# Graph network with four layers: destination strips of 20 in place of 25, and one matmul of 500 columns for a tile's pair counts

### What does this kernel compute?

```python
src = randint(0, 3125, 100000); dst = randint(0, 3125, 100000)
order = argsort(dst); src, dst = src[order], dst[order]

# layer 0: by relation
hr = einsum('nd,rdo->rno', x, weight)            # 8 relations
agg = segment_sum(hr[edge_type, src], dst)
x = layernorm(x + relu(agg + x @ self_loop_weight + bias))
# layer 1: mean of messages
h = leaky_relu(concat([x[src], edge_attr]) @ W1.T)   # 80 wide
mean_nbr = segment_sum(h, dst) / maximum(deg, 1)
x = layernorm(x + leaky_relu(concat([x, mean_nbr]) @ W2.T + b2))
# layer 2: attention, layer 3: sum of neighbours
msg = h[src] * softmax_weight(src, dst)          # summed over dst
agg = segment_sum(x[src], dst)
```

### What does the change do?

The strip of destinations becomes VW = 20 nodes; the number of high digits of a source, until now the same constant, becomes HI = 25 of its own and keeps the low digit at 125 values. A key has 25 x 20 = 500 values, and the pair counts of a tile are one matmul of 500 columns within one PSUM bank, in place of one of 500 and one of 125 columns. The relation one-hots and sums have 8 x 20 = 160 columns (before 200), the products of an iteration 80 (before 100), the one-hots of the message pass 20 (before 25). The comparison of the keys has 501 elements (before 626), the matrix of counts 25 rows of 3145 (before 3150). The dense passes keep 25 matmuls per window.

```diff
-VW = 25
-SB = N // VW
+VW = 20
+HI = 25
+SB = N // HI
 NPAD = N + VW
 VISITS = N // VW + 1
-KEYS = VW * VW
+KEYS = HI * VW
...
-        cnt = counts[0:SB, 0:VW * NPAD].rearrange("p (h d) -> p h d", h=VW)
+        cnt = counts[0:SB, 0:HI * NPAD].rearrange("p (h d) -> p h d", h=HI)
...
-        pair_bank = [flat(t)[0:SB, 512 - (KEYS - SB):512 + SB] for t in (p0, p1)]
+        pair_bank = [t[0:SB, 0, 0:KEYS] for t in (p0, p1)]
...
                 def count_pairs(par):
                     bank = pair_bank[par]
                     for k in range(T):
-                        pe.matmul(bank[:, 0:KEYS - SB], lohot[:, par, k, 0:SB],
-                                  keyhot[:, par, k, 0:KEYS - SB], start=(k == 0), stop=(k == T - 1))
-                        pe.matmul(bank[:, KEYS - SB:KEYS], lohot[:, par, k, 0:SB],
-                                  keyhot[:, par, k, KEYS - SB:KEYS], start=(k == 0), stop=(k == T - 1))
+                        pe.matmul(bank, lohot[:, par, k, 0:SB], keyhot[:, par, k, 0:KEYS], start=(k == 0), stop=(k == T - 1))
...
-                for h in range(VW):
+                for h in range(HI):
                     last = pe.matmul(dense_bank[l][j][:, 0:wide], cbf[cbf_slot[j]][:, h, :],
-                                     parts[l][:, h, 0:wide], start=(h == 0), stop=(h == VW - 1))
+                                     parts[l][:, h, 0:wide], start=(h == 0), stop=(h == HI - 1))
```

More of the change, by code:

```diff
@@ L132, in resgnn @@
         x = xfull[0:WIN, :, :]
-        early = sb("early", [P, (NW * F + NPAD) * 4 + 64], U8)
+        early = sb("early", [P, (NW * F + NPAD) * 4 + 84], U8)
         base = carve(early, WIN, 0, NW * F, F32).rearrange("p (w f) -> p w f", w=NW)
@@ L168, in resgnn @@
         parg = carve(turns, P, at, SLOTS * 3 * T, F32).rearrange("p (b a k) -> p b a k", b=SLOTS, a=3)
-        cbf = [carve(turns, SB, n * 2 * VW * WIN, VW * WIN, BF16).rearrange("p (h d) -> p h d", h=VW) for n in range(3)]
-        cbf += [carve(buf, SB, at, VW * WIN, BF16).rearrange("p (h d) -> p h d", h=VW)
+        cbf = [carve(turns, SB, n * 2 * HI * WIN, HI * WIN, BF16).rearrange("p (h d) -> p h d", h=HI) for n in range(3)]
+        cbf += [carve(buf, SB, at, HI * WIN, BF16).rearrange("p (h d) -> p h d", h=HI)
                 for buf, at in ((early, NW * 3 * TABW[3] * 2), (indices, 0))]
@@ L194, in resgnn @@
         left = carve(indices, WIN, 2 * NG * T * 4, CH * (F + HEADS), F32).rearrange("p (j f) -> p j f", j=CH)
-        own = carve(turns, WIN, 2 * 2 * VW * WIN, CH * F, F32).rearrange("p (j f) -> p j f", j=CH)
+        own = carve(turns, WIN, 2 * 2 * HI * WIN, CH * F, F32).rearrange("p (j f) -> p j f", j=CH)
         f5 = CH * F * 4
```

### What does the profiler show before the change?

One profiled execution on the slowest core, in us unless ns is written; L12 is line 12 of the kernel. 1 busy time (PEld: TensorE's weight loads), 2 busy tenths in 40 slices (PEclk: granted clock), 3 DMA queues, 4 the chain that ended last, 5 costly groups with the idle time before them and its releaser, 6 DMA issues.

```text
span 2165.6 us, 54538 instructions
## 1 busy us (share of the span) xinstructions
PE 1828.9 (84%) x14440; PEld 1477.7 (68%) x14441; DVE 1570.5 (73%) x4357; ACT 1099.0 (51%) x2585; POOL 1366.1 (63%) x1395
## 2 busy tenths in 40 slices
PE   3888888888888888886799999999999997599697
PEld 1655565555565656654688888888888886477486
DVE  7676666776676666674599999999999996445356
ACT  6777777777777777772122222222222223555352
POOL 6677777777777777772677777777777772311011
PEclk9999999999999999995799999999999997599798
DMA  7333333333333333331233333333333330000000
GB/s 227 81 87 92 91 91 91 88 90 91 92 91 91 87 90 92 91 83 24 50 66 68 65 68 63 68 63 68 64 68 65 68 64 19 25 7 12 13 12 18
DMA packets 210675, 150.54 MB, mean 70 GB/s; under 512 B 129611, under 2 KB 182080, under 8 KB 210514
## 3 DMA queue, kind: packets, MB, share of 16 engines
q0 software_dynamic: 54144, 96.52, 18.6%
q1 hardware_dynamic: 155954, 52.03, 10.2%
q10 hardware_dynamic: 544, 1.61, 0.2%
HBM read 141.79 MB, written 8.25 MB: 69 GB/s over the span
## 4 chain that ended last, share of the span: by engine, by line
issue 27%; POOL 25%; PE 18%; DVE 13%; ACT 7%; DMA 6%; DVEq 2%; ACTq 1%; POOLq 0%; PEldq 0%; SPq 0%; PEld 0%
POOL early L505 13%; POOL turns L505 12%; PE banks L1074 8%; DMA early<-table_x,idx 5%; DVE late L1556 3%; PE banks L912 3%; ACT turns L634 3%; ACT shared L644 2%; PE banks L1127 1%; DVE shared L1545 1%; PE banks L1022 1%; DVE turns L1556 1%; DVE shared L1341 1%; PE banks L918 1%; PE banks L886 1%
## 5 line engine op out<-in xcount | busy, mean ns | idle before, releaser
L505 POOL DMA_INDIRECT early<-table_x,idx x736 | 718.0, 976 | 240.6 <-issue 207.4
L505 POOL DMA_INDIRECT turns<-table_msg,idx x588 | 572.3, 973 | 184.2 <-issue 180.5
L1022 PE MATMUL banks<-acc,late 125*128 125x240 bf16 x3528 | 389.2, 267 | 29.1 <-DVE turns L1563 29.1
L1022 PEld LDWEIGHTS banks<-acc,late 125*128 125x128 bf16 x3528 | 340.4, 99 | 51.6 <-issue 34.5
L912 PE MATMUL banks<-turns,early 128*128 128x200 bf16 x2352 | 237.5, 251 | 102.8 <-DMA early<-table_x,idx 101.6
L1556 DVE TENSOR_SCALAR late<-srow,nodes 125x512 bf16<-125x512 f16 x882 | 283.3, 388 | 43.3 <-issue 25.8
L1412 DVE TENSOR_SCALAR late<-iota,turns 128x626 bf16<-128x626 f16 x784 | 264.8, 400 | 65.9 <-ACT turns L593 50.2
L1432 DVE TENSOR_TENSOR counts<-counts,banks 125x625 f32 x196 | 158.0, 806 | 211.7 <-PE banks L912 209.7
L593 ACT ACTIVATE idx<-indices 128x4 int32 (+1 forms) x392 | 77.2, 198 | 452.2 <-DVEq L1602 443.6
L912 PEld LDWEIGHTS banks<-turns,early 128*128 128x128 bf16 x2352 | 197.3, 98 | 159.5 <-DMA early<-table_x,idx 151.5
L904 PE MATMUL banks<-late 128*125 128x500 bf16 x784 | 248.9, 396 | 64.1 <-DVE late L1415 30.5
(11 more groups left out here) (173 smaller groups left out, 2836.9 us busy)
## 6 DMA issues: line engine op xcount, KB each, us to landing
turns<-in_ea_t SPq DMA_DIRECT2D x196, 64.0 KB
early<-table_x,idx POOLq DMA_INDIRECT x736
turns<-in_src SPq DMA_DIRECT2D x49, 224.0 KB
shared<-in_src SPq DMA_DIRECT2D x48, 224.0 KB
turns<-table_msg,idx POOLq DMA_INDIRECT x588
table_x<-late SPq DMA_DIRECT2D x5, 420.0 KB
x<-in_x_windows SPq DMA_DIRECT2D x5, 320.0 KB, 7.2
acc<-in_x_t SPq DMA_DIRECT2D x1, 1562.5 KB
```

What stands on the lines that cost most here:

```text
L505: pool.indirect_dma_start(rows[:, b, k, 0:TABW[l]] if l > 0 else xrows[:, b, k, :, :].rearrange("p m f -> p (m f)"), None, tables[l].ap(), ...
L1022: last = pe.matmul(picked[t], hot_of(w)[:, t, :], ypieces[:, w, :], start=(w == 0), stop=(w == NW - 1))
```

### How long did it take before?

| | |
|---|---|
| time, median of 3 runs | 2170.47 us (2169.68 to 2172.03) |
| profiled execution: its own time, its span | 2167.4 us, 2165.6 us |
| PE (TensorE matmuls) busy | 1828.9 us, 84% of the span |
| DVE (VectorE) busy | 1570.5 us, 73% |
| POOL (GpSimd) busy | 1366.1 us, 63% |
| ACT (ScalarE) busy | 1099.0 us, 51% |
| gathers of the relation pass, line 505 | 736, 718.0 us busy, 976 ns each |
| gathers of the message pass, line 505 | 588, 572.3 us busy, 973 ns each |

### What happened to the run time?

The kernel now needs 0.5% less time.

| | before | after |
|---|---|---|
| time, median of 5 runs each | 2169.68 us (2169.29 to 2172.03) | 2160.66 us (2151.19 to 2163.94) |
| ratio after / before, 95% interval | | 0.995 (0.9934 to 0.9965) |
| profiled execution: own time, span | 2167.4 us, 2165.6 us | 2151.2 us, 2149.4 us |
| DVE busy | 1570.5 us | 1512.8 us |
| PE busy | 1828.9 us | 1757.1 us |

The change is faster by 0.5%; the medians differ by 9.0 us. The five runs of the changed kernel spread over 13 us, the five of before over 3 us. The profiled execution above is the fastest of its five; a profile of another follows with the experiments.

What follows compares the result with a forecast made beforehand. GpSimd's gather issue rate was taken to bound both edge passes; fill and drain (1 to 2 us) and slightly less slowed gathers (1 to 2 us) gave 2170.5 - 3 = 2167.5 us, range 2157 to 2174.

Steps and rivals of the forecast that it cites:

- GpSimd's gathers bound both edge passes: Relation and message passes: GpSimd's gather rate sets the time; 471 gathers of 1.278 us fill 602 us, 510 fill 651.
- TensorE's saved matmul: Relation pass: TensorE loses the 125-column matmul, four per group, 223 ns each, beside the gather chain, as TensorE already waits.
- The gathers are slowed a little less by VectorE, a few ns each, 1 to 2 us in all: Relation pass: less VectorE work slows each of 736 gathers a few ns less, a gain of 1 to 2 us.
- the way to be faster than forecast: Relation pass: visible relief of GpSimd, 20 ns on each gather, about 2153 us; chance of faster 0.29.
- No second visits: Groups of 512 edges span about 16 destinations; strips of 20 hold nearly all, so practically no second visits.
- Fill and drain, 1 to 2 us: Start and end of the passes: less work beside the gathers shortens fill and drain by 1 to 2 us.
- The clock: Relation pass: TensorE's granted clock falls from 0.98 to 0.8, costing some 12 us, 2182 us; chance of slower 0.09.

### Why the time fell, and where the prediction was right and wrong

The prediction was 2167.5 us with a range of 2157 to 2174; measured were 2160.66 us, 0.5% faster. The range holds it, but by its width: forecast was a gain of 3 us, measured were 9, and the outcome held likeliest, within 0.2% (0.62, against 0.29 for faster), did not come. The 9 us are the sum of a gain that was mis-sized and a loss that was not foreseen.

**Main cause.** In the relation pass the time is the number of gathers times their spacing, and the change made gathers shorter without touching them. In the kernel before, VectorE's comparison of the source digits (128 x 504 elements, two inputs in SBUF, 0.67 us) regularly ended 0.4 us after a gather had started, and each of the 41 gathers so hit took 1.24 us in place of 0.94. After the change VectorE has 0.10 us less of key comparisons a group and 0.13 us less of the add in front of them, and the comparison mostly falls into the middle of a gather instead. (With key comparisons of the old width put back, 32 gathers were long in place of 25; the add was not tried by itself, so what part each has in the shift is open.) Long gathers: 45 before, 6 and 25 in two executions after; relation pass 951.2, then 932.9 and 941.2 us.

That it is the collision and not the smaller work is shown by removing it: in the kernel before, with strips of 25 and more work on VectorE, writing that comparison as four one-source ones took the long gathers from 45 to 2, the relation pass from 951.2 to 939.2 us and the time from 2168.23 to 2154.38 us. With the same edit the changed kernel took 2154.99 us, and its relation pass 939.8 us: with the collision gone from both, the strips bring nothing more in sum. That edit has a small drag of its own, so it does not show that the strips' own share is exactly nothing; the changed kernel's fastest execution had 932.9 us. In the execution after with 6 long ones, the 39 that are gone are worth about 0.3 us x 39 = 12 of its 18 us; stalls of GpSimd in the first iterations are another 2.7 us (idle beyond the usual 0.31 us, 10.3 before and 7.6 after), and smaller delays of single gathers, by 0.02 to 0.15 us, the rest. The 9 us between the medians are a relation pass shorter by 10 to 18 us less a message pass longer by 3.5 to 5.4 us.

The Trainium skill, SBUF — State Buffer, section "Who interferes with whom", says that a VectorE instruction with two SBUF inputs contends with a GpSimd instruction that reads SBUF, through a shared read interface. The traces agree as far as they go: the stretched gathers are those with that comparison running at their start (41 of 41 in the kernel before where it ended 0.4 us in). The same page of the Trainium skill, section "SBUF: two separate sides", says that whichever starts first has the ports for its whole instruction; here the traces differ: a comparison that started 0.56 us into a gather took its usual 0.67 us and the gather its usual 0.95, while one that started 0.08 us into a gather made it 1.57 us. So the gather, though it started first, did not hold the comparison off for its whole length, and what was seen of the collision lies at the gather's start.

**GpSimd's gathers bound both edge passes.** Right. In the relation pass 471 gathers, each 1.278 us from its start to the next, filled a stretch of 600 us before, and 478 of 1.256 us fill it after. TensorE's saved matmul was off the path: putting a second matmul back did not cost time (2155.3 us, against 2159.6 for the changed kernel beside it).

**The gathers are slowed a little less by VectorE, a few ns each, 1 to 2 us in all.** This is the step that failed, in size and in kind. I took what VectorE adds to the gathers as a small drag on each of them. Most of it was 45 gathers with 0.3 us each, one in sixteen. The relief was 22 ns a gather (976 to 954) in one profiled execution and 11 (to 965) in the other, 16 and 8 us: 12 and 7 us of it from long gathers, and the rest, 4 and 1 us, from small delays, the only part that I had reckoned with. I had named 20 ns as the way to be faster than forecast, for 2153 us, and that is what the fastest of the five came to, 2151 us.

**No second visits.** Right: 784 key comparisons, four for each of 196 groups, in both kernels.

**Fill and drain, 1 to 2 us.** Not shown: in the fastest execution the stretches behind the two passes shrank by 1.3 and 0.3 us and GpSimd's stalls by 2.7 us, but these stalls do not follow the work. They were 7.6 and 7.7 us in two executions of the changed kernel and 11.1 us in one that differs from it only by instructions that are never executed, against 10.3 before.

**The clock.** I had it as the way to be slower: the granted clock in the relation pass might fall to 0.8, TensorE's 497 us busy in 600 would become 608, and that would cost 12 us. That sum used the work before the change: 454 us at 0.98 would be 556 us at 0.8, an estimate from the profile's rows, still inside 600. The granted clock did fall, from 0.98 to between 0.93 and 0.98, with TensorE's busy time in 600 us down from 497 to between 454 and 470. But no cost of TensorE's slower matmuls was seen: with the two-source comparison gone, strips of 20 at a clock of 0.94 gave the same relation pass (939.8 us) as strips of 25 at 0.99 (939.2 us), though a small cost may hide behind the smaller work. The clock may matter through the phases. In the changed kernel's execution with 25 long gathers, stretches with a clock of 0.97 or more had 2 long gathers of 318, those below it 21 of 343; with never-executed matmuls added it was 2 of 509 and 12 of 155, but with a second matmul that is executed 10 of 362 and 10 of 299, so the link is loose. Nor is a wider spread of the changed kernel's times established: its runs spread over 13 us and, in a second set, over 6, those of the kernel before over 3, 7 and 10 us in three sets. With the two-source comparison gone, four runs each spread over only 1.4 us (strips of 25) and 2.1 us (strips of 20), which fits times that vary by the collisions. That a lower clock moves VectorE's comparison by making it wait longer for TensorE is argued from this, not shown by a run. The Trainium skill, TensorE: Matmul & The Clock Gate, part 1, says that the gate grants half or all of 2.4 GHz by how busy TensorE has been; the average of 0.93 beside 470 us of TensorE work in 600 agrees, while the fastest execution kept 0.98 beside 454 us, so the work alone does not give the clock here.

**Not in the prediction at all.** The message pass grew from 754.4 to 757.85 and 759.8 us. It is no fixed cost of narrower strips: with strips of 20 and a second matmul in the relation pass alone it took 754.4 us, on the chip where the changed kernel took 759.8. With instructions that are never executed added to TensorE's program it took 752.9 us, though the changed kernel was not run beside that on the same chip. Why is open.

### What carries over to other kernels?

Where an engine is full and its instructions are a few per cent longer in the mean than at their shortest, look at them one by one before calling it a drag: here 45 of 736 carried most of it, and one other instruction, in 41 of them at the same offset, was behind them. Then remove the collision (here by one-source comparisons, worth 13.9 us) rather than shrink work that happens to move it; a gain that is only a shift of phase comes and goes from run to run. So one profile is not enough for such a gain: two executions of the changed kernel had 6 and 25 long gathers, and their relation passes differed by 8 us.

### What did the runs show of the hardware that I had not expected?

- A gather issued by GpSimd that starts while a VectorE comparison with two SBUF inputs has 0.4 us to go took 1.21 to 1.25 us (once 1.37) in place of 0.95, every time it was seen (41 of 41 before the change, 23 of 23 in one execution after). With the comparison ending 0.1 us after the gather's start (59 gathers before the change), or starting within 0.05 us ahead of it so that it ended 0.7 us in (19 in the same execution), the gather took 0.95 us; in these 19 the comparison itself took 0.73 us in place of 0.67.
- In nine cases over four profiled executions, one of them in the kernel before, such a comparison started 0.01 to 0.08 us into a gather, and the gather took 1.50 to 1.58 us.
- Eight matmuls with their weight loads for each group, in a branch that is never taken, went with another, untouched loop of 752.9 us in place of 758 to 760. The two were not run side by side on one chip, so the cause is not shown.
- The granted clock of one and the same kernel over the same stretch was 0.98 in one execution and 0.93 in another.
